# Feature stage of a vision tower: the absolute value of four of six bands moves to ScalarE, and the weight W arrives and is split in three parts

## What was changed

For bands 0, 1, 3 and 4 VectorE no longer makes the absolute value of the turns; ScalarE makes it between the sine and the cosine, and waits for it with a semaphore of its own. Bands 2 and 5 keep it on VectorE. W arrives in three transfers with a semaphore each, and VectorE reduces each part as it comes. W's raw copy moves to the end of the work buffer, so that the first band's angles can be made while W is still needed. The high halves and the float32 chunks of W are made by ScalarE, part by part; VectorE makes the angles of the first band before the low halves of W, which follow ScalarE's high halves part by part.

```diff
--- before.py
+++ after.py
@@ -89,7 +89,8 @@
         w_hl = sb("w_hl", [P, NCH, 2, DIM], F16)
         per_pair = 2 * (2 * FULL + 1)
         w_full = w_hl[:, :, :, :].rearrange("p c a d -> p (c a d)").bitcast(F32).rearrange("p (c d) -> p c d", c=NCH)
-        wabs = sb("wabs", [P, 1], F32)
+        wabs = sb("wabs", [P, BANDS // 2], F32)
+        own_max = sb("own_max0", [P, 1], F32)
         wmax = sb("wmax", [P, 1], F32)
         scale = sb("scale", [P, 1], F32)
         unscale = sb("unscale", [P, 1], F32)
@@ -99,7 +100,8 @@
         h_lo = sb("h_lo", [P, TB, DIM], F32)
         acc = [ctx.enter_context(nc.psum_tensor(f"acc{i}", [P, TB, 512], F32)) for i in range(2)]
 
-        w_in, fr_in = sem("w_in"), sem("fr_in")
+        w_in, fr_in = [sem(f"w_in{u}") for u in range(BANDS // 2)], sem("fr_in")
+        scale_set, w_high, w_low, abs_ready = sem("scale_set"), sem("w_high"), sem("w_low"), sem("abs_ready")
         x_in = [sem(f"x_in{a}") for a in range(2)]
         own, maxed, w_max_ready, w_ready, quarter_ready = (
             sem("own"), sem("maxed"), sem("w_max_ready"), sem("w_ready"), sem("quarter_ready"))
@@ -112,14 +114,20 @@
         feat_used = [sem(f"feat_used{i}") for i in range(2)]
         h_ready, h_out = sem("h_ready"), sem("h_out")
         UNITS = BANDS // 2
-        w_raw = work[:, 0:NCH * DIM]
+        w_raw = work[:, 8 * WIDE - NCH * DIM:]
+        raw = w_raw.rearrange("p (c d) -> p c d", c=NCH)
+        WHOLE = (2 * FULL - 2, per_pair - 2)
+        SPLIT_CHUNKS = ((0, WHOLE[0]), (WHOLE[0] + 2, WHOLE[1]))
+        ON_SCALAR = (0, 1, 3, 4)
         block = ctx.enter_context(nc.Block())
 
         @block.sync
         def _(sp):
             for counter in counters:
                 sp.sem_inc(counter, START)
-            sp.dma_start(w_raw, w).then_inc(w_in, 16)
+            for u in range(UNITS):
+                cols = slice(u * per_pair * DIM, (u + 1) * per_pair * DIM)
+                sp.dma_start(w_raw[:, cols], w[:, cols]).then_inc(w_in[u], 16)
             sp.dma_start(fr[:, :], freqs).then_inc(fr_in, 16)
 
             def load(i, a):
@@ -143,26 +151,22 @@
 
         @block.gpsimd
         def _(pool):
-            pool.wait_ge(maxed, START + 1)
-            nc.gpsimd.partition_all_reduce(wmax[:, :], wabs[:, :], P, RMAX).then_inc(w_max_ready, 1)
+            pool.wait_ge(maxed, START + UNITS + 1)
+            nc.gpsimd.partition_all_reduce(wmax[:, :], own_max[:, :], P, RMAX).then_inc(w_max_ready, 1)
 
         @block.vector
         def _(dve):
             done = Done(dve, own)
             nc.vector.memset(quarter[:, :], float(np.pi / 2)).then_inc(quarter_ready, 1)
-            dve.wait_ge(w_in, START + 16)
-            nc.vector.tensor_reduce(wabs[:, :], w_raw, AX_X, ALU.max, apply_absolute_value=True).then_inc(maxed, 1)
+            for u in range(UNITS):
+                dve.wait_ge(w_in[u], START + 16)
+                nc.vector.tensor_reduce(wabs[:, u:u + 1], w_raw[:, u * per_pair * DIM:(u + 1) * per_pair * DIM], AX_X, ALU.max,
+                                        apply_absolute_value=True).then_inc(maxed, 1)
+            dve.wait_ge(maxed, START + UNITS)
+            nc.vector.tensor_reduce(own_max[:, :], wabs[:, :], AX_X, ALU.max).then_inc(maxed, 1)
             dve.wait_ge(w_max_ready, START + 1)
             power_of_two_scale(nc.vector, done, wmax[:, :], scale[:, :], unscale[:, :], tmp[:, :])
-            raw = w_raw.rearrange("p (c d) -> p c d", c=NCH)
-            done(nc.vector.tensor_scalar(w_hl[:, :, 0, :], raw, scale[:, 0:1], None, ALU.mult))
-            done(nc.vector.scalar_tensor_tensor(w_hl[:, :, 1, :], raw, scale[:, 0:1], w_hl[:, :, 0, :],
-                                                ALU.mult, ALU.subtract))
-            for c in (2 * FULL - 2, per_pair - 2):
-                done(nc.vector.tensor_scalar(w_full.rearrange("p (u c) d -> p u c d", c=per_pair)[:, :, c:c + 2, :],
-                                             raw.rearrange("p (u c) d -> p u c d", c=per_pair)[:, :, c:c + 2, :],
-                                             scale[:, 0:1], None, ALU.mult))
-            nc.vector.memset(tmp[:, :], 0.0).then_inc(w_ready, 1)
+            nc.vector.memset(tmp[:, :], 0.0).then_inc(scale_set, 1)
             dve.wait_ge(fr_in, START + 16)
 
             def angles(i, a, b):
@@ -181,6 +185,8 @@
                     last = nc.vector.scalar_tensor_tensor(turns[n][:, lo:hi], xt[a][:, lo:hi], fr[:, f:f + 1],
                                                           whole[:, lo:hi], ALU.mult, ALU.subtract)
                 last.then_inc(angle_steps, 1)
+                if b in ON_SCALAR:
+                    return
                 dve.wait_ge(angle_steps, START + i * (2 * BANDS) + (2 * b + 2))
                 hi = parts[-1][1]
                 nc.vector.tensor_scalar(whole[:, 0:hi], turns[n].bitcast(I32)[:, 0:hi], 0x7FFFFFFF, None,
@@ -215,6 +221,15 @@
                         tokens(i - 1, 1 - a)
 
             angles(0, 0, 0)
+            for u in range(UNITS):
+                dve.wait_ge(w_high, START + u + 1)
+                for first, end in SPLIT_CHUNKS:
+                    chunks = slice(u * per_pair + first, u * per_pair + end)
+                    last = nc.vector.scalar_tensor_tensor(w_hl[:, chunks, 1, :], raw[:, chunks, :], scale[:, 0:1], w_hl[:, chunks, 0, :],
+                                                          ALU.mult, ALU.subtract)
+                last.then_inc(w_low, 1)
+            dve.wait_ge(w_low, START + UNITS)
+            nc.vector.memset(tmp[:, :], 0.0).then_inc(w_ready, 1)
             image(0, 0, before=False)
             with dve.Fori(0, IMAGES // 2 - 1) as pair:
                 image(pair * 2 + 1, 1)
@@ -225,15 +240,30 @@
         @block.scalar
         def _(act):
             act.wait_ge(quarter_ready, START + 1)
+            act.wait_ge(scale_set, START + 1)
+            for u in range(UNITS):
+                for first, end in SPLIT_CHUNKS:
+                    chunks = slice(u * per_pair + first, u * per_pair + end)
+                    nc.scalar.activation(w_hl[:, chunks, 0, :], raw[:, chunks, :], ACT.Copy, scale=scale[:, 0:1])
+                for c in WHOLE:
+                    chunks = slice(u * per_pair + c, u * per_pair + c + 2)
+                    last = nc.scalar.activation(w_full[:, chunks, :], raw[:, chunks, :], ACT.Copy, scale=scale[:, 0:1])
+                last.then_inc(w_high, 1)
             act.wait_ge(w_ready, START + 1)
             with act.Fori(0, IMAGES) as i:
                 for b in range(BANDS):
                     n, hi = b % 2, (FULL + b % 2) * TOKENS
-                    act.wait_ge(turns_ready[n], START + i * UNITS + (b // 2 + 1))
+                    if b in ON_SCALAR:
+                        act.wait_ge(angle_steps, START + i * (2 * BANDS) + (2 * b + 2))
+                    else:
+                        act.wait_ge(turns_ready[n], START + i + 1)
                     act.wait_ge(low_ready[n], START + i * UNITS + b // 2)
                     act.wait_ge(waves_used[n], START + i * UNITS + b // 2)
                     nc.scalar.activation(waves[n][:, 0, 0:hi], turns[n][:, 0:hi], ACT.Sin,
                                          scale=TURN).then_inc(waves_ready[n], 1)
+                    if b in ON_SCALAR:
+                        nc.scalar.activation(absturns[n][:, 0:hi], turns[n][:, 0:hi], ACT.Abs).then_inc(abs_ready, 1)
+                        act.wait_ge(abs_ready, START + i * len(ON_SCALAR) + ON_SCALAR.index(b) + 1)
                     nc.scalar.activation(waves[n][:, 1, 0:hi], absturns[n][:, 0:hi], ACT.Sin, bias=quarter[:, 0:1],
                                          scale=-TURN).then_inc(waves_ready[n], 1)
                     act.wait_ge(waves_ready[n], START + i * (2 * UNITS) + (2 * (b // 2) + 2))
```

## What the kernel has to compute

```python
def _L0_tok_ref(xyz, freq_bands, W):                       # xyz: 16 x 3 x 512 x 192, six bands, W: 192 x 6912
    xb = 2.0 * jnp.pi * xyz[..., None] * freq_bands
    feat = jnp.concatenate([jnp.sin(xb), jnp.cos(xb)], axis=-1)
    feat = feat.reshape(b, n, -1)
    return jnp.einsum('bnf,of->bno', feat, W)

h = _L0_tok_ref(x, L0_tok_freq_bands, L0_tok_W)            # then attention, norms and experts on h
```

## Baseline

| what | value |
|---|---|
| time, median of 3 runs | 5095.28 us (5089.06 to 5112.28) |
| the profiled execution: its own time, its span | 5082.8 us, 5081.0 us |
| busy share of the span: TensorE, VectorE, ScalarE | 90%, 74%, 60% |
| busy from 200 to 300 us (feature stage): TensorE, VectorE, ScalarE | 96.30, 97.91, 79.61 of 100 us |
| granted TensorE clock, mean of the span; from 200 to 300 us | 0.941; 1.00 |
| first sine of ScalarE; first matmul of the stage | 54.81 us; 61.56 us |

### One profiled run, no edit

One profiled execution on the slowest core, in us unless ns is written; L12 is line 12 of the kernel. 1 busy time (PEld: TensorE's weight loads), 2 busy tenths in 40 slices (PEclk: granted clock), 3 DMA queues, 4 the chain that ended last, 5 costly groups with the idle time before them and its releaser, 6 DMA issues. The chain is left out here.

```text
span 5081.0 us, 191812 instructions
## 1 busy us (share of the span) xinstructions
PE 4568.4 (90%) x84561; PEld 3640.2 (72%) x84562; DVE 3744.7 (74%) x8549; ACT 3051.0 (60%) x4474; POOL 310.8 (6%) x349
## 2 busy tenths in 40 slices
PE   5999999885999999999999999999999278599990
PEld 4777777642788888888888888888888144377770
DVE  8999999743577777777777777777777644355557
ACT  4777777633566666666666666666664234377771
POOL 0000000000000000000000000000000014433330
PEclk9999999986999999999999999999999576699995
DMA  1000000032000000000000000000000222322214
GB/s 63 33 35 27 27 27 27 29 98 66 14 16 17 22 16 16 22 17 16 16 23 16 16 21 17 16 16 23 16 12 9 92 89 97 112 69 67 71 60 152
DMA packets 164003, 203.02 MB, mean 40 GB/s; under 512 B 66736, under 2 KB 141744, under 8 KB 160752
## 3 DMA queue, kind: packets, MB, share of 16 engines
q1 hardware_dynamic: 149680, 159.86, 10.5%
q0 software_dynamic: 13632, 32.66, 1.8%
HBM read 123.64 MB, written 68.81 MB: 38 GB/s over the span
## 5 line engine op out<-in xcount | busy, mean ns | idle before, releaser
L653 PE MATMUL y_ps<-k_sb,x_sb 128*12 128x256 f16 x58368 | 1683.4, 273 | 13.3 <-DVE x_sb L890 13.0
L653 PEld LDWEIGHTS y_ps<-k_sb,x_sb 128*12 128x12 bf16 x58368 | 1425.6, 88 | 186.9 <-issue 24.4
L772 ACT ACTIVATE y_sb<-y_ps 128x256 f32<-128x256 f32 x912 | 348.3, 382 | 841.8 <-PE y_ps L653 841.8
L781 ACT ACTIVATE k_new<-cos,k_bias 128x512 f32<-128x512 f32 x768 | 520.9, 683 | 171.2 <-PE cos L680 171.2
L663 PEld LDWEIGHTS turned_x<-rows_in,y_sb 128*128 128x128 f32 x3648 | 477.7, 191 | 118.3 <-issue 71.6
L921 DVE CUSTOM_DVE_ANT_0 plan<-plan,u_rows,v_last 128x512 f32<-128x512 f32 x768 | 535.2, 744 | 4.3 <-issue 0.3
L663 PE MATMUL turned_x<-rows_in,y_sb 128*128 128x16 f32 x3648 | 526.6, 258 | 8.4 <-ACT y_sb L772 8.2
L256 PE MATMUL acc<-w_hl,feat_h 128*128 128x384 f16 x2688 | 454.6, 327 | 87.5 <-ACT feat_h L241 87.5
L795 ACT ACTIVATE plan<-plan,p_bias,p_scale 128x1024 f32<-128x1024 f32 x384 | 464.2, 1238 | 9.7 <-DVE p_scale L932 9.7
L909 DVE TENSOR_TENSOR plan<-k_sb 128x1024 f32<-128x1024 f16 x384 | 459.3, 1217 | 0.0
L936 DVE TENSOR_TENSOR k_sb<-k_new,k_sb 128x2048 f16<-128x2048 f32 x192 | 436.1, 2272 | 30.4 <-ACT k_sb L789 30.4
(11 more groups left out here) (256 smaller groups left out, 7199.3 us busy)
## 6 DMA issues: line engine op xcount, KB each, us to landing
x_in_sb<-expert_rows SPq DMA_DIRECT2D x39, 528.0 KB, 3.7
xt<-in_x_dram SPq DMA_DIRECT2D x16, 1280.0 KB, 5.9
q_left<-q_parts SPq DMA_DIRECT2D x192, 64.0 KB, 3.0
q_right<-q_parts SPq DMA_DIRECT2D x192, 64.0 KB, 3.0
y<-expert_results SPq DMA_DIRECT2D x32, 384.0 KB, 3.7
v_parts<-v_sb SPq DMA_DIRECT2D x16, 408.0 KB, 2.4
v_in_sb<-v_parts SPq DMA_DIRECT2D x48, 136.0 KB, 3.5
h_tokens<-h_sb SPq DMA_DIRECT2D x16, 384.0 KB, 2.5
```

The costliest lines, as they stand in the source:

```text
L653: last = nc.tensor.matmul(y[a][32 * c:32 * c + XW, :, :], high[:, j, XW * h:XW * (h + 1)], k_sb[s][:, h, :, at:at + P], start=(h == 0 and ...
L772: nc.scalar.activation(y_sb[a][:, :, :], y[a][:, :, :], ACT.Copy).then_inc(rows_read[a], 1)
L781: nc.scalar.activation(k_new[h % 2][:, c, :], cos[:, c % 2, :], ACT.Exp, bias=k_bias[:, 0:1], scale=1.0 / (REG * Q_SCALE ** 2), accum_out= ...
```

## Measured

The kernel now needs 0.68% more time.

The changed kernel took 5129.43 us (median of 10 runs, 5110.48 to 5149.19) and the kernel before 5097.75 us beside it (10 runs, 5084.99 to 5112.28). The ratio taken from the runs is 1.0068, with a 95% interval of 1.0050 to 1.0086; the quotient of the two medians, 1.0062, lies inside it. The kernel became slower, by 31.7 us of the medians. The profiled executions differ by 28.8 us (spans 5109.8 and 5081.0 us).

What follows compares the result with a forecast made beforehand. No engine full; each band bound by the longer of ScalarE's chain and VectorE's low halves plus next angles. 33 us over 15 images plus about 5 for the first, less 16 at the start: +22, 5117 us, range 5098 to 5138.

Steps and rivals of the forecast that it cites:

- the longer of two chains: Feature stage: each of an image's six bands takes the longer of ScalarE's chain and VectorE's low halves, then next angles.
- about a sine: Moved absolute values in the feature stage: each costs ScalarE 2.1 us in the mean, 2.34 in odd bands.
- after overlaps: Feature stage: the band terms' +2.4 us an image was lowered to 2.2, so 33 us over 15 images.
- The gain at the start: Before the first image: the first sine moves from 53.5 to about 37 us, a gain of 16.
- The first image: First image of the feature stage: about 5 us longer, as VectorE has no low halves and limited nothing in band 0.
- inside the half per cent: Whole program: net +22 us, 0.4% more, so counted as the same, chance 0.50.
- a rival worth +164 us: ScalarE's feature loop: eight table reloads an image at 1.28 us, 5281 us; slower as a whole had chance 0.42.
- The rival by which TensorE would set the pace: Feature stage: engines run loosely, TensorE's remaining 26 us of waits and the 16 go, about 5053 us; faster had chance 0.08.
- the hand-over: Feature stage: ScalarE's first sine needs VectorE's angles; VectorE's low halves of the band before wait for ScalarE's high halves.

Runs made afterwards that it cites:

- the new start alone: The changed kernel with all six absolute values back on VectorE, keeping W in three parts and high halves on ScalarE: 5078.11 against 5083.83 us, ratio 0.9988.

## Looking back

### Why the prediction was right in its mechanism and too low in its sum

The main cause: the absolute values of bands 1 and 3 were moved onto an engine that had no idle time in just those bands. Before, ScalarE fills bands 1 and 3 without a gap (8.22 us each); each grows by the length of the new instruction, to 10.56 and 10.59 us. Moving only these two onto ScalarE, in the kernel before, delayed the stage's end by 36.5 us (an estimated 6 of them by a wait for TensorE that the changed kernel doesn't have); moving only bands 0 and 4 delayed it by 1.4 us; and putting bands 1 and 3 back in the changed kernel ended the stage 37.8 us earlier.

- The prediction said that no engine is full, that ScalarE and VectorE hand buffers to each other, and that each band takes the longer of two chains. This held in every band of an image: bands 1 and 3 were to grow by 2.4 us and grew by 2.34 and 2.37, band 0 was to gain 0.8 and gained 0.89, band 2 was to lose the absolute value's 1.49 and lost 1.53, and bands 4 and 5 stayed at 10.75 and 8.33 us.
- It put an absolute value on ScalarE at about a sine. It measured 1.89 us on 2,048 columns and 2.32 on 2,560, the sine 1.90 and 2.34.
- The sum of these terms was put at +2.4 us an image and then lowered to 2.2 "after overlaps". The terms as written add up to +2.5, and no measured number stands behind what was taken off; the image took 61.2 instead of 58.9 us, +2.3. That the forecast came so near is in part luck.
- The gain at the start was the term that was sized too large: 16 us were forecast and 14.6 measured. The first sine was put at 37 us; the first image began at 38.92. The forecast left out that ScalarE loads a table of its own before the first high half of W (1.28 us at 23.02). VectorE then waited 1.45 us for the first high halves and 0.47 and 0.48 us for the two other parts, so the load holds back all three; this is read from the trace, and no run leaves the load out.
- The first image grew by 5.0 us, as forecast.
- The step that failed is the conclusion that the loss stays "inside the half per cent": +22 us were forecast, the stage's end moved by 25.1 us and the program by 31.7 us of the medians (ratio 1.0068, 1.0050 to 1.0086). 1.4 of the missing 3.1 us in the stage are the start, the rest is a period 0.1 us longer, over 15 images.
- The part behind the stage was taken as unchanged, as its code is. In the profiled pair it took 3.7 us more, which is less than executions of one kernel differ by: the ten of the kernel before lie 27.3 us apart. What varies there in the profiles is TensorE's granted clock. With bands 1 and 3 put back on VectorE the stage ended 12.7 us earlier and the program gained nothing (1.0001, 0.9986 to 1.0016). In that kernel's profiled execution, the slowest of its ten, the untouched stretch from the last store of the attention to the first load of the experts took 458 us, where the kernel before took 422 and the changed one 421. In its last 381 us the granted clock was 0.60 and TensorE was busy for 294.4 us, in the last 345 us of the stretch in the kernel before it was 0.69 and 256.5 us. The new start is not needed for it: in the profile of the kernel with the absolute values alone the stretch took 454 us, at 0.62 in the last 376.
- Executions with the same mean clock show the gains in the total. At 0.941 the kernel before took 5082.15 to 5085.91 us (six executions), the one with the new start alone 5067.43 to 5070.16 (three), the one with bands 1 and 3 put back 5072.68 and 5076.08 (two). The last two kernels ran at a lower clock for the most part, with medians of 0.939 and 0.938 where the kernel before had 0.941 and 0.942 beside them, which agrees with the gain that their totals lack. Why their clock was lower stays open.
- That alternating sines and absolute values would reload ScalarE's table was held against the forecast as a rival worth +164 us. It didn't happen: the loop has 16 table loads after as before, one an image, and none between a sine and an absolute value. The Trainium skill (ScalarE: Activation LUTs, Table sets) says that cheap functions such as abs are in every set; the trace agrees, with 64 absolute values and no load of their own.
- The rival by which TensorE would set the pace and the program gain 42 us is refuted: with most of TensorE's low products left out, the image still took 61.4 us, and TensorE waited 138.8 us for features from 150 to 900 us instead of 38.5.

### What to carry to other kernels

Where two engines hand buffers to each other step by step, write down for each step which of the two chains ends it, and move work only into steps where the receiving engine waits; a mean busy share (60% here for ScalarE, 80% in the stage) doesn't tell which steps those are. A wait that shrinks on one engine is no gain while another engine's wait for it grows by as much. And judge a change of one stage by that stage's last instruction as well as by the total, since the untouched rest here varied by more than the change: one stretch of it took 420 to 458 us in the eight profiled executions, the longer the lower TensorE's granted clock was there. Where the clock of each execution is known, compare executions at the same clock.

### What the runs showed of the hardware

In some images a wait of TensorE cost it more than the wait. In the changed kernel TensorE waited 2.69 us for the features of band 3, and its next weight loads came 0.32 us apart, half the rate of those after them, as at the lower of its two clock levels (1.2 and 2.4 GHz); timeline after (PEld is the weight load, the number in brackets the wait):

```profile
507.51 6.91 PE L286 MATMUL acc<-w_hl,feat_h 128*128 128x384 f16 x32 [2.69 <-ACT feat_h L271]
507.81 0.15 PEld L286 LDWEIGHTS acc<-w_hl,feat_h 128*128 128x128 f16 x1 [0.17 <-issue]
508.13 0.15 PEld L286 LDWEIGHTS acc<-w_hl,feat_h 128*128 128x128 f16 x1 [0.17 <-issue]
...
510.68 3.35 PEld L286 LDWEIGHTS acc<-w_hl,feat_h 128*128 128x128 f16 x21 [0.16 <-issue]
...
997.19 5.37 PE L286 MATMUL acc<-w_hl,feat_h 128*128 128x384 f16 x32 [2.60 <-ACT feat_h L271]
```

The last 21 come 0.16 us apart. The same 32 products took 5.37 us before, where TensorE had waited 1.85 us, and 6.91 us here; the granted clock from 500 to 600 us was 1.00 before and 0.97 here. The length of the wait alone doesn't decide it. In the same kernel the 32 products of band 3 took 5.37 us in earlier images after a wait just as long (2.70 us, at 385.14), 6.78 at 446.34 after 2.70, 6.9 to 7.1 in the images after that, with waits of 2.60 to 2.69, and 5.37 again in the last image after 2.60. What brings the lower clock in one image and not in another stays open.

In the changed kernel these 1.5 us lie off the hand-over: from the second on its images took 61.18 to 61.22 us with and without them. With the absolute values of bands 1 and 3 alone on ScalarE band 0 is shorter (9.11 us in an early image), and there the lower clock did cost time. Where the products of band 3 took 5.37 us (at 702.22 and 762.79), the next image took 60.58 and 60.56 us; where they took 6.95 us (at 823.36), the next took 61.12. Seven waits of ScalarE for TensorE (12.9 us between 350 and 900 us) appeared in that kernel where its first images, at a clock of 1.00, had none.
